# Axial attention with a pair bias and three long convolutions on one core: the pair bias turned on TensorE, in place of a store to DRAM and a load back

## The chip, the cores and the metric

One core of one Trainium2 chip. The metric is device microseconds of one execution. The kernel before was run three times: 1480.96, 1482.87 and 1488.83 us, median 1482.87 us. The profile shown here is of one further execution that took 1484.51 us.

## The reference

An input x of 64 channels, each 256 x 256, goes through four layers. Layer 0 is row-wise attention over each channel: eight heads of 32 columns, a bias `pb` that comes from a pair tensor of 256 x 256 x 128 and is the same for all 64 channels, then a residual and a layer norm. Layers 1 to 3 are long convolutions with a separable filter, which a small sine network makes.

```python
def _L0_conv_ref(msa, pair, Wq, bq, Wk, bk, Wv, bv, Wpb, bpb, Wo, bo, gamma, beta):
    q = (msa @ Wq + bq).reshape(B, N, L, H, Hd)      # k, v likewise
    scores = jnp.einsum('bnihd,bnjhd->bnhij', q, k) / jnp.sqrt(jnp.float32(Hd))
    pb = jnp.transpose(pair @ Wpb + bpb, (0, 3, 1, 2))
    scores = scores + pb[:, None]
    attn = jax.nn.softmax(scores, axis=-1)
    attn_out = jnp.einsum('bnhij,bnjhd->bnihd', attn, v).reshape(B, N, L, D)
    attn_out = attn_out @ Wo + bo
    x = msa + attn_out
    mu = jnp.mean(x, axis=-1, keepdims=True)
    var = jnp.var(x, axis=-1, keepdims=True)
    return (x - mu) * jax.lax.rsqrt(var + EPS) * gamma + beta

def _L1_conv_ref(x, z, Xw1, ..., bias, L):           # layers 2 and 3 likewise
    hx = _implicit_filter(z, Xw1, ..., t, deltas)     # three sine layers, then a decay
    hy = _implicit_filter(z, Yw1, ..., t, deltas)
    k = jnp.transpose(jnp.einsum('ijk,imk->ijmk', hx, hy)[0], (2, 0, 1))
    y = jnp.fft.irfft2(rfft2(x) * rfft2(k) / fft_size)[..., :L, :L]
    return y + x * bias[:, None, None]
```

## The kernel before

Every engine has its own program, written out by hand, and the engines meet at semaphores. Stage one prepares what all channels share; then a loop runs over the 64 channels, software-pipelined, with a few channels in flight at a time: PE order in `step` of the tensor block, and a `step` on each of the other engines. The loop is not touched by the change.

Stage one does three things at once.

- The filters. `filter_layer(stage)` on PE, a chain of vector instructions on DVE, `sine(stage)` on ACT, three times; then DVE makes `taps`, ACT stores them to `filters_dram`. After the taps, DVE splits the weights W into a high and a low half (`WS`).
- The pair bias. The pair tensor (32 MB) is laid out by the host as 128 partitions (its 128 columns) by 65536 positions. SP loads it in 16 chunks of 2 MB (16 rows i of 256 columns j) into two buffers, `pair_sb[0]` and `pair_sb[1]`; the first two loads wait for nothing, and each later one waits on `pb_mm` until PE has multiplied what was in that buffer (`load_pairs`). For a chunk PE makes eight products (`pair_chunk`, L387): 512 positions each, four of them beside each other on 32 output partitions of one PSUM bank. The even chunks use both `T_bank`, the odd ones `A_bank[1]` and `C_bank[1]`. ACT adds the bias and copies the two banks to `pb_stage` (L562), then issues four stores to `pb_dram` in DRAM (L569), 32 KB each. There the eight heads lie apart; SP loads them back into `PB`, with query rows on the partitions: the first half of the rows after chunk 7 (`load_pb`, 1024 KB), 96 rows after chunk 13, the last 32 rows after chunk 15. DVE waits for all three before its first row maxima (`pb_loaded`).
- Channel 0's first steps. Once the weights and the first channel are split, PE projects q and k of channel 0 (`project_T`), then v (`values(0)`), and q of channel 1 (`next_q(1)`). DVE splits q and k into `QKS`, which DMAs spread into `STACK`, four pieces of four DMAs: pieces 0 and 1 from ACT's queue, pieces 2 and 3 from SP's queue after the loads of `PB`.

The first row maxima on DVE (`maxima(0, 0)`, L769, which reads `PB`) begin the loop; the exponentials on ACT (`exps`, L612) follow them. Before these ACT runs one exponential of nothing, `exp_first` (L605), to load the table of functions early.

Of the kernel before, what the change touches and what calls it, by code (L numbers as in the profile page):

```python
# [18 lines left out]
L = 256  # L19
D = 256  # L20
P = 128
B = L // P
H = 8
HD = D // H
Q = H // 4
C_PAIR = 128
# [6 lines left out]
PI_BELOW = 3.1415925  # L33
PAIR_ROWS = 16


def build(nc, x, xT, pairT, w, wpb, bpb, bcol, brow, zT, w1, w2, fbias, decay, ident, cbias, out):
    fp32 = mybir.dt.float32
# [6 lines left out]
    filters_dram = nc.dram_tensor("filters_dram", (LAYERS, P, PAD), fp32, kind="Internal").ap()  # L45
    pb_dram = nc.dram_tensor("pb_dram", (H, L, L), fp32, kind="Internal").ap()

    with ExitStack() as ctx:
        def sb(name, shape, dtype=fp32):
            return ctx.enter_context(nc.sbuf_tensor(name, shape, dtype))  # L50
# [4 lines left out]
        def sem(name):  # L55
            return ctx.enter_context(nc.semaphore(name))
# [22 lines left out]

        pair_sb = [sb(f"pair_sb{u}", [P, PAIR_ROWS * L]) for u in range(2)]  # L80
        pb_stage = [sb(f"pb_stage{u}", [P, 2, 512]) for u in range(2)]
        PB = sb("PB", [P, H, B, L])
# [33 lines left out]

        PAIR_BANKS = (T_bank, (A_bank[1], C_bank[1]))

# [12 lines left out]
        pb_copied = sem("pb_copied")  # L131
        pb_stored = [sem("pb_stored0"), sem("pb_stored1")]
        pb_loaded = sem("pb_loaded")
        xt_loaded = sem("xt_loaded")
# [120 lines left out]
        def _(sp):  # L255
            def load_pair(u, chunk):
                sp.dma_start(pair_sb[u][:, :], pairT[:, bass.ds(chunk * (PAIR_ROWS * L), PAIR_ROWS * L)])\
# [24 lines left out]

            def load_pairs(g):

                for u in range(2):
                    sp.wait_ge(pb_mm, 2 * g + (u + 1))
                    load_pair(u, 2 * g + (u + 2))

            def load_pb(b, first, rows, chunks):

                for u in range(2):
                    sp.wait_ge(pb_stored[u], 64 * (chunks // 2))
                src = bass.AP(tensor=pb_dram.tensor, offset=pb_dram.offset + (b * P + first) * L,
                              ap=[[L, rows], [L * L, H], [1, L]])
                sp.dma_start(PB[first:first + rows, :, b, :], src).then_inc(pb_loaded, 16)

            CHUNKS = L // PAIR_ROWS
            half, late = CHUNKS // 4 + 1, CHUNKS // 2 - 1
            load_pairs(0)
            sp.wait_ge(xts_ready, 2)  # L300
            load_xt(1)
            with sp.Fori(1, half) as g:
                load_pairs(g)
            load_pb(0, 0, P, CHUNKS // 2)
            with sp.Fori(half, late) as g:
                load_pairs(g)
            load_pb(1, 0, P - 2 * PAIR_ROWS, CHUNKS - 2)
            load_pb(1, P - 2 * PAIR_ROWS, 2 * PAIR_ROWS, CHUNKS)

            stack(sp, 0, 2)  # L310
# [53 lines left out]
        def _(pe):  # L364
# [13 lines left out]

            def pair_chunk(g, first):
                for u in range(2):  # L380
                    pe.wait_ge(pair_loaded[u], 16 * g + 16)
                    if not first:
                        pe.wait_ge(pb_copied, 4 * g + (2 * u - 2))
                    for k in range(2):
                        for c in range(4):
                            run = 4 * k + c
                            last = nc.tensor.matmul(PAIR_BANKS[u][k][32 * c:32 * c + 32, :], wpb_sb[:, :],  # L387
                                                    pair_sb[u][:, 512 * run:512 * (run + 1)], start=True, stop=True)
                    last.then_inc(pb_mm, 1)

            pe.wait_ge(filt_loaded, 16 * 5)
            filter_layer(0)
            pe.wait_ge(wpb_loaded, 32)
            for stage in range(1, 4):
                pair_chunk(stage - 1, stage == 1)
                filter_layer(stage)
            pair_chunk(3, False)

# [105 lines left out]


            values(0)
            next_q(1)
            with pe.Fori(4, L // PAIR_ROWS // 2) as g:
                pair_chunk(g, False)
            pe.wait_ge(pb_copied, 2 * (L // PAIR_ROWS))  # L510

# [37 lines left out]
        def _(act):  # L549
# [5 lines left out]

            def pair_chunk(g, first):
                for u in range(2):
                    act.wait_ge(pb_mm, 2 * g + (u + 1))
                    if not first:
                        act.wait_ge(pb_stored[u], 64 * g)  # L560
                    for k in range(2):
                        nc.scalar.activation(pb_stage[u][:, k, :], PAIR_BANKS[u][k][:, :], ACT.Identity,  # L562
                                             bias=bpb_sb[:, 0:1]).then_inc(pb_copied, 1)
                    act.wait_ge(pb_copied, 4 * g + (2 * u + 2))
                    for c in range(4):
                        dst = bass.AP(tensor=pb_dram.tensor,
                                      offset=pb_dram.offset + (2 * g + u) * (PAIR_ROWS * L) + c * 512,
                                      ap=[[L * L, H], [4 * 512, 2], [1, 512]])
                        act.dma_start(dst, pb_stage[u][32 * c:32 * c + H, :, :]).then_inc(pb_stored[u], 16)  # L569

            act.wait_ge(wpb_loaded, 32)
            for stage in range(3):
                sine(stage)
                pair_chunk(stage, stage == 0)

# [4 lines left out]
            nc.scalar.mul(bq_scaled[:, :], bcol_sb[:, 0, :], SCALE).then_inc(bq_ready, 1)  # L580
            pair_chunk(3, False)

# [16 lines left out]
            copy_k(0)  # L599
            pair_chunk(4, False)  # L600
            stack(act, 0, 0)
            stack(act, 0, 1)
            with act.Fori(5, L // PAIR_ROWS // 2) as g:
                pair_chunk(g, False)
            nc.scalar.activation(exp_first[:, :], bpb_sb[:, :], ACT.Exp)  # L605
# [67 lines left out]
        def _(dve):  # L673
# [63 lines left out]
            split_low(0, 1)  # L737
            dve.wait_ge(pb_loaded, 16 * 3)

# [287 lines left out]
```

## Time and profile before

| | |
|---|---|
| median of 3 runs | 1482.87 us (1480.96 to 1488.83) |
| profiled execution: its own time | 1484.51 us |
| profiled execution: span from first to last instruction | 1482.7 us |
| PE busy | 1393.0 us (94%) |
| DVE busy | 1192.3 us (80%) |
| POOL busy | 1061.4 us (72%) |
| ACT busy | 1032.2 us (70%) |
| HBM read, written | 122.09 MB, 19.46 MB |

The shares are averages over two stages with different limits. The page's view of the span in 40 slices of 37 us shows them: in the first four slices PE is busy four to eight tenths, POOL hardly, and the DMA engines eight or nine tenths; from slice five on PE is at nine or more until the end. A share of DMA is the mean over the core's 16 DMA engines; some short stretches read a little over 1.

### The profile page before, as it was taken

The numbers are of one execution on the slowest core, as the hardware profiler recorded it, in microseconds if no ns is written. First come the engines' busy times: TensorE is split into PE (matmuls) and PEld (weight loads), VectorE is DVE, ScalarE is ACT, GpSimd is POOL, SyncE is SP. The second block draws the span as 40 slices with busy tenths as digits, with TensorE's granted clock in tenths as the row PEclk, the third lists the DMA queues.
The fourth block names the chain that finished last, engine by engine and source line by source line (L and its number), as shares of the span: only waits on it lengthen the run. The fifth ranks groups of instructions, "written<-read, shape, count | busy, mean of one in ns | idle before, by whom it ended". The sixth has DMA issues, their size and how long they took to land.

```text
span 1482.7 us, 46410 instructions
## 1 busy us (share of the span) xinstructions
PE 1393.0 (94%) x11952; PEld 1233.5 (83%) x11952; DVE 1192.3 (80%) x4129; ACT 1032.2 (70%) x3303; POOL 1061.4 (72%) x1733
## 2 busy tenths in 40 slices
PE   4545899999999999999999999999999999999997
PEld 1203799999999999999999999999999999999986
DVE  3302788888888888888888888888888888888884
ACT  1215777777777777777777877777777777777772
POOL 0001677878778887878778787787877888787874
PEclk8857999999999999999999999999999999999999
DMA  9888688778887888888888888988888898988883
GB/s 355 346 297 222 142 188 182 171 177 176 186 174 172 178 175 184 174 171 181 181 184 168 175 178 176 186 171 178 176 180 180 171 180 175 185 172 172 181 168 65
DMA packets 187237, 276.10 MB, mean 186 GB/s; under 512 B 24145, under 2 KB 126417, under 8 KB 185169
## 3 DMA queue, kind: packets, MB, share of 16 engines
q1 hardware_dynamic: 184672, 272.13, 82.4%
q10 hardware_dynamic: 2544, 3.74, 0.8%
q8 instruction: 9, 0.15, 0.0%
q14 instruction: 12, 0.09, 0.0%
HBM read 122.09 MB, written 19.46 MB: 95 GB/s over the span
## 4 chain that ended last, share of the span: by engine, by line
PE 90%; DMA 6%; SPq 1%; issue 1%; DVE 1%; ACT 0%; POOL 0%; ACTq 0%; DVEq 0%; POOLq 0%
PE T_bank L436 15%; PE C_bank L200 11%; PE C_bank L210 9%; PE S_bank L412 9%; PE A_bank L453 8%; PE A_bank L465 6%; PE A_bank L424 6%; PE A_bank L231 6%; PE C_bank L202 6%; PE C_bank L231 6%; PE C_bank L215 6%; DMA pair_sb<-in_pairT 6%; PE A_bank L387 1%; PE C_bank L387 1%; SPq L242 1%
## 5 line engine op out<-in xcount | busy, mean ns | idle before, releaser
L920 POOL TENSOR_SCALAR PR<-PR,inv_sum 128x256 f32<-128x256 f32 x1024 | 545.9, 547 | 326.1 <-DVE inv_sum L778 317.2
L612 ACT ACTIVATE PR<-PR,neg_max 128x256 f32<-128x256 f32 x1024 | 511.4, 507 | 9.2 <-DVE neg_max L769 9.2
L769 DVE CUSTOM_DVE_ANT_0 PR<-S_bank,PB 128x256 f32<-128x256 f32 x1024 | 385.1, 417 | 164.9 <-PE S_bank L412 93.1
L436 PE MATMUL T_bank<-ident_sb,PR 128*128 128x128 f32 x2048 | 291.2, 275 | 3.5 <-POOL PR L920 3.5
L626 ACT COPY PT<-T_bank 128x512 f32<-128x512 f32 x384 | 213.6, 591 | 108.3 <-PE T_bank L436 103.2
L210 PE MATMUL C_bank<-TYS,US 128*128 128x256 f32 x1152 | 264.2, 318 | 2.9 <-ACT U L641 2.9
L436 PEld LDWEIGHTS T_bank<-ident_sb,PR 128*128 128x128 f32 x2048 | 230.2, 141 | 31.2 <-POOL PR L920 29.9
L412 PE MATMUL S_bank<-STACK 128*128 128x256 f32 x1024 | 224.5, 311 | 11.5 <-DVE neg_max L769 8.4
L200 PE MATMUL C_bank<-TP,X 128*128 128x256 f32 x768 | 230.6, 382 | 4.1 <-issue 2.3
L640 ACT CAST US<-C_bank 128x256 fp32r<-128x256 f32 x192 | 71.2, 371 | 207.7 <-PE C_bank L202 207.7
L612 ACT ACTIVATION_READ_ACCUMULATOR PR<-PR,neg_max 128x1 f32 x1024 | 198.8, 194 | 0.0
L412 PEld LDWEIGHTS S_bank<-STACK 128*128 128x128 f32 x1024 | 151.6, 191 | 39.7 <-DVE neg_max L769 24.7
L210 PEld LDWEIGHTS C_bank<-TYS,US 128*128 128x128 f32 x1152 | 175.6, 190 | 4.1 <-ACT U L641 4.1
L202 PEld LDWEIGHTS C_bank<-TP,X 128*128 128x128 f32 x768 | 146.5, 191 | 20.0
L202 PE MATMUL C_bank<-TP,X 128*128 128x128 f32 x768 | 148.0, 275 | 0.0
L215 PE MATMUL C_bank<-TP,U 128*128 128x128 f32 x768 | 146.9, 272 | 0.0
L909 POOL TENSOR_TENSOR TYS<-TP,TYS 128x256 fp32r<-128x256 f32 x192 | 141.6, 737 | 5.7
L453 PE MATMUL A_bank<-PT,V 128*32 128x256 f32 x2048 | 137.0, 385 | 0.5 <-issue 0.5
L928 POOL TENSOR_TENSOR XR<-XR,brow_sb 128x256 f32<-128x256 f32 x128 | 128.6, 1024 | 0.0
L200 PEld LDWEIGHTS C_bank<-TP,X 128*128 128x128 f32 x768 | 117.7, 192 | 5.2 <-issue 5.2
L729 DVE TENSOR_TENSOR QKS<-QK,QKS 128x512 fp32r<-128x512 f32 x128 | 119.2, 931 | 2.2
L215 PEld LDWEIGHTS C_bank<-TP,U 128*128 128x128 f32 x768 | 117.6, 189 | 0.0
(64 smaller groups left out, 2352.2 us busy)
## 6 DMA issues: line engine op xcount, KB each, us to landing
STACK<-QKS SPq DMA_DIRECT2D x1016, 128.0 KB, 3.2
TP<-filters_dram SPq DMA_DIRECT2D x192, 256.0 KB, 4.9
pair_sb<-in_pairT SPq DMA_DIRECT2D x16, 2048.0 KB, 10.0
XT<-in_xT SPq DMA_DIRECT2D x64, 256.0 KB, 3.5
XR<-in_x SPq DMA_DIRECT2D x64, 256.0 KB, 3.9
out<-OUT SPq DMA_DIRECT2D x64, 256.0 KB, 4.8
pb_dram<-pb_stage ACTq DMA_DIRECT2D x64, 32.0 KB
W<-in_w SPq DMA_DIRECT2D x4, 256.0 KB, 12.9
```

Source lines behind the costliest of these rows:

```text
L200: nc.tensor.matmul(psum[:, cols], lhs[:, 0, m * P:(m + 1) * P], tile[:, ::-1], start=True, stop=False)
L202: last = nc.tensor.matmul(psum[:, m * L + P:(m + 1) * L], lhs[:, 1, m * P:(m + 1) * P], tile[:, :P - 1:-1], start=False, stop=True)
L210: return nc.tensor.matmul(psum[:, m * L:(m + 1) * L], US[:, up, m * P:(m + 1) * P], TYS[:, layer, tp, ::-1], start=start, stop=stop)
L215: nc.tensor.matmul(psum[:, m * L + P:(m + 1) * L], U[:, m * P:(m + 1) * P], TP[:, layer, 1, :P - 1:-1], start=False, stop=False)
L231: last = nc.tensor.matmul(psum[:, m * L:(m + 1) * L], WS[:, which, wp, k, m * P:(m + 1) * P], XTS[:, xp, k, :], start=(i + k == 0), stop=( ...
L412: last = nc.tensor.matmul(S_bank[h % 2][:, b * L:(b + 1) * L], STACK[:, h // 2, 0, h % 2, b * P:(b + 1) * P], STACK[:, h // 2, 1, h % 2, : ...
L436: last = nc.tensor.transpose(T_bank[h % 2][:, j * L + b * P:j * L + (b + 1) * P], PR[:, h, b, j * P:(j + 1) * P], ident_sb[:, :])
L453: last = nc.tensor.matmul(A_bank[1][32 * c:32 * c + 32, q * L:(q + 1) * L], V[:, j, HD * h:HD * (h + 1)], PT[:, h, j, :], start=(j == 0), ...
L612: nc.scalar.activation(PR[:, h, b, :], PR[:, h, b, :], ACT.Exp, bias=neg_max[:, h, b:b + 1], scale=-1.0, accum_out=row_sum[:, h, b:b + 1]) ...
L626: nc.scalar.copy(PT[:, h, :, :], T_bank[h % 2][:, :]).then_inc((pt_even, pt_odd)[h % 2], 1)
L769: nc.vector.tensor_tensor_reduce(out=PR[:, h, b, :], in0=S_bank[h % 2][:, b * L:(b + 1) * L], in1=PB[:, h, b, :], scale=-1.0, scalar=3.0e3 ...
L920: nc.gpsimd.tensor_scalar(PR[:, h, b, :], PR[:, h, b, :], inv_sum[:, h, b:b + 1], 1.0, ALU.mult, ALU.mult).then_inc(norm_done, 1)
```

## The change

The pair tensor is laid out anew by the host: query rows innermost, so that a chunk of 2 MB now holds 32 columns j of one half of the query rows (128 rows i). A product of 512 positions is then four columns j by 128 rows. Each copy in `pb_stage`, 128 partitions by 512, is turned by PE: four transposes of 128 x 128 into `A_bank[1]` or `C_bank[1]`, after which the query rows lie on the partitions. ACT copies the 128 values per partition that are used (4 x 4 columns of 8 heads) into `PB` itself, at steps of 2 KB from head to head. `pb_dram`, its 64 stores and three loads are gone. All products now go through `T_bank`, and `pb_stage` is one buffer of two halves.

The order of stage one is new. PE and ACT have all 16 chunks written out, with the turn of a half one half behind its product. SP's loads wait, chunk by chunk, for the product of the chunk two before. All four pieces of `STACK` for channel 0 go to SP's queue. PE waits for all eight constants before its first product (the identity matrix is one of them). The filter steps stand after chunks 1, 3 and 6, the projections after chunk 9, `values(0)` after chunk 10, `next_q(1)` after chunk 11. DVE's wait for `PB` moves into `maxima(0, 0)`.

```diff
-        "pairT": a["L0_conv_pair"][0].transpose(2, 0, 1).reshape(C_PAIR, L * L),
+        "pairT": a["L0_conv_pair"][0].reshape(B, P, L, C_PAIR).transpose(3, 0, 2, 1).reshape(C_PAIR, L * L),
...
+            def next_pair(chunk):
+                sp.wait_ge(pb_mm, 2 * chunk - 2)
+                load_pair(chunk % 2, chunk)
+
+            for chunk in range(2, CHUNKS):
+                next_pair(chunk)
+                if chunk == 4:
+                    sp.wait_ge(xts_ready, 2)
+                    load_xt(1)
+                if chunk == CHUNKS - 4:
+                    stack(sp, 0, 0)
+                if chunk == CHUNKS - 3:
+                    stack(sp, 0, 1)
             stack(sp, 0, 2)
             stack(sp, 0, 3)
...
+            def pair_bias(chunk, k):
+
+                u = chunk % 2
+                if k == 0:
+                    pe.wait_ge(pair_loaded[u], 16 * (chunk // 2) + 16)
+                wait(pe, pb_copied, 2 * chunk + (k - 1))
+                for c in range(4):
+                    run = 4 * k + c
+                    last = nc.tensor.matmul(T_bank[k][32 * c:32 * c + 32, :], wpb_sb[:, :],
+                                            pair_sb[u][:, 512 * run:512 * (run + 1)], start=True, stop=True)
+                last.then_inc(pb_mm, 1)
+
+            def turn_bias(chunk, k):
+
+                if chunk < 0:
+                    return
+                pe.wait_ge(pb_copied, 2 * chunk + (k + 1))
+                wait(pe, pb_ready, 2 * chunk + (k - 1))
+                for t in range(4):
+                    last = nc.tensor.transpose(TURN_BANKS[k][:, t * P:(t + 1) * P],
+                                               pb_stage[:, k, t * P:(t + 1) * P], ident_sb[:, :])
+                last.then_inc(pb_turned, 1)
+
+            def pair_chunk(chunk):
+                pair_bias(chunk, 0)
+                turn_bias(chunk - 1, 1)
+                pair_bias(chunk, 1)
+                turn_bias(chunk, 0)
 
             pe.wait_ge(filt_loaded, 16 * 5)
             filter_layer(0)
             pe.wait_ge(wpb_loaded, 32)
+            pe.wait_ge(const_loaded, 16 * 8)
...
+            def turned(chunk, k):
+
+                if chunk < 0:
+                    return
+                act.wait_ge(pb_turned, 2 * chunk + (k + 1))
+                b, j = divmod(chunk * CHUNK_J + 16 * k, L)
+                nc.scalar.copy(PB[:, :, b, j:j + 16].rearrange("p h (c t) -> p t c h", c=4),
+                               TURN_BANKS[k][:, :].rearrange("p (t c e) -> p t c e", t=4, c=4)[:, :, :, 0:H])\
+                    .then_inc(pb_ready, 1)
...
-            dve.wait_ge(pb_loaded, 16 * 3)
...
+                    if isinstance(n, int) and n == 0 and h == 0:
+                        dve.wait_ge(pb_ready, (b + 1) * CHUNKS)
```

Three places show the order. First PE at the start of stage one, from its first product to the second filter step: of before, then of the change. `ident_sb` is the identity matrix, `hid` the filters' hidden layer.

```order
L387 MATMUL T_bank<-pair_sb,wpb_sb 32x512 [waits pair_loaded0,wpb_loaded]
L387 MATMUL T_bank<-pair_sb,wpb_sb 32x512 x7
L387 MATMUL A_bank<-pair_sb,wpb_sb 32x512 [waits pair_loaded1]
L387 MATMUL A_bank<-pair_sb,wpb_sb 32x512 x3
L387 MATMUL C_bank<-pair_sb,wpb_sb 32x512 x4
L375 MATMUL S_bank<-hid,w_sb 64x256 [waits filt_sin]
```

```order
L374 MATMUL T_bank<-pair_sb,wpb_sb 32x512 [waits pair_loaded0,const_loaded,wpb_loaded]
L374 MATMUL T_bank<-pair_sb,wpb_sb 32x512 x7
L385 MATMUL A_bank<-ident_sb,pb_stage 128x128 [waits pb_copied]
L385 MATMUL A_bank<-ident_sb,pb_stage 128x128 x3
L374 MATMUL T_bank<-pair_sb,wpb_sb 32x512 [waits pb_copied,pair_loaded1]
L374 MATMUL T_bank<-pair_sb,wpb_sb 32x512 x3
L385 MATMUL C_bank<-ident_sb,pb_stage 128x128 [waits pb_copied]
L385 MATMUL C_bank<-ident_sb,pb_stage 128x128 x3
L374 MATMUL T_bank<-pair_sb,wpb_sb 32x512 [waits pb_copied]
L374 MATMUL T_bank<-pair_sb,wpb_sb 32x512 x3
L385 MATMUL A_bank<-ident_sb,pb_stage 128x128 [waits pb_ready,pb_copied]
...
L362 MATMUL S_bank<-hid,w_sb 64x256 [waits filt_sin]
```

The first product now waits for the constants too, and between the products of two chunks stand turns that wait for ACT's copy; the second filter step comes behind all of them.

Second, ACT at the end of stage one, for the last chunk of before and the last rows of the change.

```order
L562 ACTIVATE pb_stage<-A_bank,bpb_sb 128x512 [waits pb_stored1,pb_mm]
L562 ACTIVATE pb_stage<-C_bank,bpb_sb 128x512
...
L569 ISA [waits pb_copied]
L569 DMA pb_dram<-pb_stage 8x2x512
...
L605 ACT_TABLE_LOAD
L605 ACTIVATE exp_first<-bpb_sb 128x1
L612 ACTIVATE PR,row_sum<-PR,neg_max 128x256 [waits max_done] x4
```

```order
L575 ACTIVATE pb_stage<-T_bank,bpb_sb 128x512 [waits pb_mm]
L584 COPY PB<-C_bank 128x4x4x8 [waits pb_turned]
L575 ACTIVATE pb_stage<-T_bank,bpb_sb 128x512 [waits pb_mm]
L584 COPY PB<-A_bank 128x4x4x8 [waits pb_turned]
L584 COPY PB<-C_bank 128x4x4x8 [waits pb_turned]
L635 ACT_TABLE_LOAD
L635 ACTIVATE exp_first<-bpb_sb 128x1
L642 ACTIVATE PR,row_sum<-PR,neg_max 128x256 [waits max_done] x4
```

The stores have gone, and the load of the table now stands right behind the last copy into `PB`.

Third, SP's queue at the end of the pair loads, of the change (before, loads of `PB` stood at this place, and pieces 0 and 1 of `STACK` were on ACT).

```order
L258 DMA pair_sb<-in_pairT 128x4096 [waits pb_mm] x8
L243 DMA STACK<-QKS 32x2x512 [waits qks_step]
L243 DMA STACK<-QKS 32x1024
L243 DMA STACK<-QKS 32x2x512 x2
L258 DMA pair_sb<-in_pairT 128x4096 [waits pb_mm]
L243 DMA STACK<-QKS 32x2x512 [waits qks_step]
L243 DMA STACK<-QKS 32x1024
L243 DMA STACK<-QKS 32x2x512 x2
L258 DMA pair_sb<-in_pairT 128x4096 [waits pb_mm] x2
```

The loads of chunks 13 and 14 are queued behind four DMAs of `STACK` each, which wait for DVE's split of q and k.

## Rows read from the trace of the kernel before

**Rows 1.** Stretches: us, busy us (count) by engine, PEclk, DMA share, GB/s.

```profile
24.00:28.00 4.00, 0.00 (x0) 0.00 (x0) 3.90 (x4) 0.00 (x0) 1.86 (x2) 0.50 1.01 431
...
72.00:76.00 4.00, 3.31 (x20) 1.88 (x24) 0.00 (x0) 0.00 (x0) 0.64 (x1) 0.77 0.12 49
76.00:80.00 4.00, 3.57 (x28) 0.76 (x20) 0.00 (x0) 1.27 (x2) 0.00 (x0) 0.80 0.28 66
...
96.00:100.00 4.00, 0.06 (x4) 0.00 (x0) 0.00 (x0) 1.27 (x2) 0.00 (x0) 0.50 1.14 248
...
180.00:1440.00 1260.00, 1260.00 (x11070) 1154.26 (x11069) 1108.46 (x3893) 955.23 (x3100) 1008.00 (x1640) 1.00 0.85 177
```

**Rows 2.** Chain of waits in order of time: start us, length us, what.

```profile
34.37 1.07 PE A_bank L387 x8
...
46.46 1.94 PE A_bank L387 x8
48.40 1.75 PE C_bank L387 x8
...
60.16 1.62 PE A_bank L387 x8
...
79.79 12.59 DMA pair_sb<-in_pairT
...
96.26 15.40 DMA pair_sb<-in_pairT
...
115.52 8.37 DMA pair_sb<-in_pairT
...
123.94 1.07 PE A_bank L387 x8
125.00 0.90 PE C_bank L387 x8
...
126.51 0.69 ACT pb_stage L562
...
134.97 1.10 ACT PR L612 x4
...
138.07 2.56 PE A_bank L231 x12
140.63 0.85 PE T_bank L436 x4
...
177.66 1.37 PE A_bank L231 x12
179.03 0.44 PE T_bank L436 x4
```

**Rows 3.** Tile `pair_sb`, first 130 us: its 16 loads, from issue to landing.

```profile
DMA to landing us min/median/max: 7.5/10.0/17.0
```

**Rows 4.** DMA issues, first 220 us: queue, count, KB each, median us to landing.

```profile
PB<-pb_dram SPq DMA_DIRECT2D x1, 1024.0 KB, 20.9
STACK<-QKS ACTq DMA_DIRECT2D x8, 128.0 KB, 10.0
...
filters_dram<-taps ACTq DMA_DIRECT2D x3, 192.0 KB, 11.9
...
brow_sb<-in_brow SPq DMA_DIRECT2D x1, 384.0 KB, 7.3
```

**Rows 5.** Timelines of SP and ACT: start us, us, engine, line, what.

```profile
14.83 0.46 SPq L278 DMA_DIRECT2D brow_sb<-in_brow  x1
...
83.66 5.39 ACTq L242 DMA_DIRECT2D STACK<-QKS  x8
...
129.12 1.28 ACT L605 ACT_TABLE_LOAD   x1 [1.92 <-issue]
130.41 0.20 ACT L605 ACTIVATE exp_first<-bpb_sb 128x1 f32<-128x1 f32 x1
```

**Rows 6.** The page, part 5: a copy of PSUM on ACT (busy us, mean ns).

```profile
L626 ACT COPY PT<-T_bank 128x512 f32<-128x512 f32 x384 | 213.6, 591 | 108.3 <-PE T_bank L436 103.2
```

More of the change, by code:

```diff
@@ L78, in build @@
         taps = sb("taps", [P, LAYERS, PAD])
-        pair_sb = [sb(f"pair_sb{u}", [P, PAIR_ROWS * L]) for u in range(2)]
-        pb_stage = [sb(f"pb_stage{u}", [P, 2, 512]) for u in range(2)]
+        pair_sb = [sb(f"pair_sb{u}", [P, CHUNK]) for u in range(2)]
+        pb_stage = sb("pb_stage", [P, 2, 512])
         PB = sb("PB", [P, H, B, L])
@@ L256, in load_pair @@
             def load_pair(u, chunk):
-                sp.dma_start(pair_sb[u][:, :], pairT[:, bass.ds(chunk * (PAIR_ROWS * L), PAIR_ROWS * L)])\
+                sp.dma_start(pair_sb[u][:, :], pairT[:, chunk * CHUNK:(chunk + 1) * CHUNK])\
                     .then_inc(pair_loaded[u], 16)
@@ L281, in _ @@
             load_x(0)
[L283 to L308, printed above, removed]
+            def next_pair(chunk):
[10 more added lines that the diff above has]
+                    stack(sp, 0, 1)
             stack(sp, 0, 2)
@@ L376, in filter_layer @@
                 last.then_inc(filt_mm, 1)
[L379 to L389, printed above, removed]
+            def pair_bias(chunk, k):
[22 more added lines that the diff above has]
+                turn_bias(chunk, 0)
             pe.wait_ge(filt_loaded, 16 * 5)
@@ L393, in _ @@
             pe.wait_ge(wpb_loaded, 32)
[L394 to L397, printed above, removed]
+            pe.wait_ge(const_loaded, 16 * 8)
+            pair_chunk(0)
+            pair_chunk(1)
+            filter_layer(1)
+            pair_chunk(2)
+            pair_chunk(3)
+            filter_layer(2)
+            pair_chunk(4)
+            pair_chunk(5)
+            pair_chunk(6)
+            filter_layer(3)
+            pair_chunk(7)
+            pair_chunk(8)
+            pair_chunk(9)
             pe.wait_ge(xts_ready, 2)
@@ L503, in conv @@
                     split_toeplitz_product(C_bank[1], layer, 3 * m + (layer + 1), c_done)
+            pair_chunk(10)
             values(0)
+            pair_chunk(11)
             next_q(1)
-            with pe.Fori(4, L // PAIR_ROWS // 2) as g:
-                pair_chunk(g, False)
-            pe.wait_ge(pb_copied, 2 * (L // PAIR_ROWS))
+            for chunk in range(12, CHUNKS):
+                pair_chunk(chunk)
+            turn_bias(CHUNKS - 1, 1)
             def step(n):
@@ L553, in sine @@
                 nc.scalar.activation(hid[:, :, :], arg[:, :, :], ACT.Sin).then_inc(filt_sin, 1)
[L556 to L569, printed above, removed]
@@ L571, in _, with pair_bias @@
-            act.wait_ge(wpb_loaded, 32)
-            for stage in range(3):
-                sine(stage)
-                pair_chunk(stage, stage == 0)
+            def pair_bias(chunk, k):
+                act.wait_ge(pb_mm, 2 * chunk + (k + 1))
+                nc.scalar.activation(pb_stage[:, k, :], T_bank[k][:, :], ACT.Identity,
+                                     bias=bpb_sb[:, 0:1]).then_inc(pb_copied, 1)
+            def turned(chunk, k):
[6 more added lines that the diff above has]
+                    .then_inc(pb_ready, 1)
@@ new lines, in pair_chunk @@
+            def pair_chunk(chunk):
+                pair_bias(chunk, 0)
+                turned(chunk - 1, 1)
+                pair_bias(chunk, 1)
+                turned(chunk, 0)
+            act.wait_ge(wpb_loaded, 32)
+            sine(0)
+            pair_chunk(0)
+            pair_chunk(1)
+            pair_chunk(2)
+            sine(1)
+            pair_chunk(3)
+            pair_chunk(4)
+            pair_chunk(5)
+            sine(2)
+            pair_chunk(6)
+            pair_chunk(7)
@@ L599, in _ @@
             copy_k(0)
[L600 to L604, printed above, removed]
+            for chunk in range(10, CHUNKS):
+                pair_chunk(chunk)
+            turned(CHUNKS - 1, 1)
             nc.scalar.activation(exp_first[:, :], bpb_sb[:, :], ACT.Exp)
```

14 lines of the change are left out of this document (8 added, 6 removed).

## The prediction

> **What bounds the kernel now.** I read the stretches first. From 180 to 1440 us PE is busy 1260.00 of 1260.00 us at the full granted clock, 2.4 GHz [rows 1]: the loop over the channels is bound by PE, and the change touches nothing in it. The first 135 us are another matter: the chain of waits there is pair loads and little else, and it leaves stage one with the first exponentials at 134.97 [rows 2]. So the change is worth what it takes from these 134.97 us, no more.
>
> How stage one's time comes about is read from the same two views. While pair loads alone run, the DMA engines move 431 GB/s [rows 1], which is 4.9 us for a chunk of 2.1 MB; a load alone takes at least 7.5 us from issue to landing [rows 3], 8.37 us for the last one [rows 2]. A buffer is loaded, multiplied, loaded again, and two buffers take turns. Where only the small stores of the bias are in the way, a buffer comes round in 12.1 us (34.37 to 46.46, where PE begins as a load lands) and 13.7 us (46.46 to 60.16), at the end in 12.2 us (111.70 to 123.94, where the landing at 111.70 is 96.26 + 15.40) [rows 2]: 6.05 to 6.85 us a chunk. In between it is worse. From 72 to 80 us the DMA engines stand nearly idle, at shares of 0.12 and 0.28 [rows 1]: PE, in its order, does the projections and their waits ahead of the chunk. Then loads of 12.59 and 15.40 us follow [rows 2], while the engines are full but move only 248 GB/s [rows 1]: the first load of `PB`, 1024 KB that took 20.9 us, and eight DMAs of `STACK` run beside them [rows 4]. From chunk 3's landing at 34.4 to chunk 15's at 123.9 [rows 2] that is 7.5 us a chunk.
>
> **The change, part by part.**
>
> *The start loses.* PE's first product now waits for all constants. The last of them, `brow_sb`, is issued at 14.83 [rows 5] and lands 7.3 us later [rows 4]: 22.1, where before the first products were done by then. Behind that wait on PE are the products of chunks 0 and 1, hence the loads of 2 and 3, and the second filter step. A chunk's products cost 1.94 + 1.75 = 3.7 us at 1.2 GHz and 1.07 + 0.90 = 2.0 us at 2.4 GHz; four transposes, taken from those of the loop, 0.85 and 0.44 us [rows 2]. PE has stood still, so it starts at 1.2 GHz: chunk 2's load goes out at 22.1 + 3.7 = 25.8 and lands 7.5 us on, at 33.3. Chunk 1 follows with two turns between, at 25.8 + 3.7 + 1.7 = 31.2 if the clock stays low, 29 if it rises; 30 taken. Chunk 3 lands 8.4 us later, at 38.4. That is 4 us later than before. The filter chain comes some 12 us later too, but its readers wait until after chunk 9 or 15, so the pair stream covers that.
>
> *The stream gains.* The stores and loads of `PB` are gone, and the projections stand where PE has other chunks' loads under way. A buffer's round is then load + first half's product + one turn + second half's product + SP's issue: 7.5 + 1.07 + 0.44 + 0.90 + 0.1 = 10.0 us at 2.4 GHz, 8.4 + 1.94 + 0.85 + 1.75 + 0.1 = 13.0 us at 1.2 GHz, so 5.0 to 6.5 us a chunk. PE's own work per chunk, with both turns, is 2.9 or 5.4 us, under the period at either clock. I take 5.8, the middle: the nearest measured rounds are 6.05 and 6.1 a chunk, which had stores in the way but no turn. Twelve chunks: 69.6 us. To that come bytes that are not pair: 1.0 MB of `STACK` and 0.6 MB of filters [rows 4], 3.7 us at 431 GB/s, and three projections of 1.37 to 2.56 us each [rows 2], both partly in the gaps of the stream: 3 us taken, 0 to 6 the bounds. SP's four `STACK` issues ahead of chunks 13 and 14 are 4 x 0.67 = 2.7 us each time (eight took 5.39 [rows 5]), within a chunk's period. Chunk 15 lands at 38.4 + 69.6 + 3 = 111.0 instead of 123.9.
>
> The Trainium skill (DMA: Bandwidth & Descriptors, "Where 436 GB/s comes from") says that between HBM and SBUF a core's share of HBM binds, at some 358 GB/s. By it a chunk could not take under an estimated 5.9 us, twelve would be 70.3 us, and the fast rival below would fall away. The 431 GB/s of rows 1 speaks against it.
>
> *The tail gains.* Before, 11.0 us lie between the last landing (123.9) and the exponentials (134.97): products, bias, stores, a load, maxima. Now: 1.07 + 0.44 + 0.90 for the products with a turn between, 0.69 for ACT's bias copy [rows 2], 0.44 and about 0.2 of drain for the last turn, some 0.3 for ACT's copy into `PB`, then the table load, 1.28 [rows 5], with the empty exponential 1.5 [rows 5], which before lay under the store. The maxima need less than that. Sum 5.6 us at 2.4 GHz, 8.1 at 1.2 GHz; 6.8 taken. The copy into `PB` is new: 128 values per partition with steps of 2 KB. From below it is free, from above I put the 591 ns of a 512-wide copy [rows 6]; the 0.3 is taken nearer the low end since it has a quarter of the values.
>
> So the exponentials start at 111.0 + 6.8 = 117.8: 17.2 us earlier.
>
> *The ramp.* Before, PE had idled and met channel 0 at half clock: twelve projection matmuls took 2.56 us instead of 1.37, four transposes 0.85 instead of 0.44 [rows 2]. Now it comes from steady work. Gain 0 to 2.6 us; 1 taken.
>
> Sum: 17.2 + 1 = 18 us from the profiled execution's 1484.5, which is 1.6 over the median of the runs: 1466 against that execution, **1465** against the median.
>
> **The rivals.**
>
> *PE stays at 1.2 GHz* (chance 0.13). Short bursts with waits between: many products before ran so [rows 2]. For it: nothing in the change fills the waits. Against: with the turns PE would be busy 5.4 of 6.2 us. Then first landings 39.7, twelve chunks of 6.2, 4 for the rest, tail 8.1: 126.2, a gain of 8.8 and none in the ramp: 1475, on the edge of what can be told.
>
> *The stream runs at its fastest* (0.10): 38 + 12 x 5.0 + 1 + 5.6 = 104.6, gain 30 with 1 to 2 of the ramp: 1453. Against: it needs the full clock from the start and no inserted work in the way.
>
> *The transfer was the bound anyway* (0.08). If chunks still come at 6.9 us, the slower of the two quiet rounds, because PE waits for ACT and ACT for PE between halves: 38.4 + 82.8 + 3 + 6.8 = 131.0, gain 4: 1479. Then the change does not do what it says, and only the tail is left.
>
> *The copies into `PB` are slow* (0.03): the way to a slower kernel. Two per chunk stand on ACT beside two bias copies of 0.69 us, in a ring with PE. Slower by over 0.5% means exponentials after 142.4, a pace of (142.4 - 38.4 - 6.8) / 12 = 8.1 us, so copies of (8.1 - 1.4) / 2 = 3.4 us. At 4 us each: 9.4 us a chunk, some 161 us in all, 1509. Against: 591 ns for four times the values [rows 6]; each value would have to cost 27 ns instead of 1.15. The Trainium skill (SBUF — State Buffer, "Specifications (TRN2)") says that SBUF wants at least two hits in a line of 16 bytes, and that every crossing to a new line costs; here each value is on a line of its own. No run here shows that price.
>
> **How the numbers follow.** Forecast 0.66, the rivals as given. A measurement of this kernel can tell about 0.5%, 7.4 us, from no change: the line is at 1475.5. Faster: 0.66 + 0.10 + 0.07, half of the low clock: 0.83. Same: its other half and the bound that stays, 0.06 + 0.08 = 0.14. Slower: 0.03. The forecast's bounds are 5.4 to 6.2 us a chunk and 0 to 6 for the rest: 1457 to 1473. The range takes in the low clock and most of the fast case: 1455 to 1476.
>
> **What would show it.** Right: PE's first product at about 22; chunk landings 5 to 6.2 us apart from chunk 4 on, with DMA shares near 0.9 and no hole at the projections; chunk 15 landing near 111; copies into `PB` of 0.2 to 0.4 us; exponentials 5.6 to 8 us after the last landing, behind the table load; from there to the end the time of before, less 0 to 3 us. Wrong: PE waiting on ACT between halves, loads issued late because SP waits for q and k, copies over 1 us, or a loop that takes longer than before.

## The result and the profile after

The changed kernel takes 1476.34 us (median of 19 runs, 1472.79 to 1479.27), the kernel before in the same runs 1483.13 (1480.28 to 1488.83): a ratio of 0.9952, 95% interval 0.9944 to 0.9960. That is 6.8 us faster, just inside the 0.5% (7.4 us) that the prediction called no change; the forecast was 18 us and 1465, and 1476.34 lies 0.3 us above the range. The profiled execution took 1476.33 us with a span of 1474.5, against 1484.51 and 1482.7 before: 8.2 us, and the working below divides those.

The stretches (us, busy us and count of PE, PEld, DVE, ACT, POOL, then PEclk, DMA share, GB/s) that answer to [rows 1]:

```profile
24.00:28.00 4.00, 4.00 (x24) 1.26 (x20) 0.00 (x0) 1.38 (x3) 1.90 (x2) 1.00 0.00 2
72.00:76.00 4.00, 4.00 (x21) 0.95 (x13) 0.00 (x0) 1.07 (x2) 0.00 (x0) 0.57 0.92 292
76.00:80.00 4.00, 1.63 (x16) 0.60 (x12) 0.00 (x0) 0.95 (x2) 0.00 (x0) 0.86 0.91 323
96.00:100.00 4.00, 1.53 (x10) 0.62 (x11) 0.00 (x0) 0.34 (x1) 0.00 (x0) 0.92 1.03 283
180.00:1440.00 1260.00, 1259.85 (x11066) 1153.98 (x11065) 1107.40 (x3899) 956.50 (x3108) 1007.18 (x1645) 1.00 0.84 177
```

The loop is as before. The hole at 72 to 80 us is filled; another has opened at 24 to 28, where the DMA engines wait for PE's late start. But look at the last two columns: in the three later stretches the DMA engines are at shares of 0.91 to 1.03 and move 283 to 323 GB/s, not 431. A full share at a low rate is the first sign of what went wrong.

The chain of waits of the changed kernel (start us, length us, what), answering to [rows 2]:

```profile
16.55 6.81 DMA brow_sb<-in_brow
23.44 3.64 PE T_bank L374 x16
...
30.60 8.74 DMA pair_sb<-in_pairT
39.38 1.07 PE T_bank L374 x8
...
42.09 10.08 DMA pair_sb<-in_pairT
...
54.93 9.96 DMA pair_sb<-in_pairT
...
67.64 11.31 DMA pair_sb<-in_pairT
79.00 1.94 PE T_bank L374 x8
...
93.73 12.43 DMA pair_sb<-in_pairT
106.21 1.93 PE T_bank L374 x8
...
110.45 11.18 DMA pair_sb<-in_pairT
121.68 1.93 PE T_bank L374 x8
```

Chunk 3 lands at 39.38, chunk 15 at 121.68: 82.3 us for twelve chunks, where the prediction had 72.6. The chain is still pair loads, and they are long. SP's wait for q and k did not hold them up: the load of chunk 13, behind four DMAs of `STACK`, went out at 93.73, as PE ended with chunk 11. The tile `pair_sb`, as [rows 3]:

```profile
its engine sat idle before it (us, times) until:
  DMA pair_sb<-in_pairT: 59.7, 24
...
  ACT pb_stage L575: 2.3, 7
...
DMA to landing us min/median/max: 7.3/9.8/14.6
```

The loads' median time is hardly changed, though no store or load of `PB` is left. What runs beside the loads instead is read from the DMA issues of the stretch 79 to 122 us, as [rows 4]:

```profile
DMA packets 1870, 14.01 MB, mean 326 GB/s; under 512 B 318, under 2 KB 327, under 8 KB 1131
...
pair_sb<-in_pairT SPq DMA_DIRECT2D x5, 2048.0 KB, 10.2
STACK<-QKS SPq DMA_DIRECT2D x16, 128.0 KB, 9.0
TP<-filters_dram SPq DMA_DIRECT2D x3, 256.0 KB, 8.1
XT<-in_xT SPq DMA_DIRECT2D x1, 256.0 KB, 9.8
```

Sixteen DMAs of `STACK`, not the eight that [rows 4] show on ACT's queue: the other eight stood on SP's queue behind the last loads and now fall beside them.

The end of stage one on ACT (timeline), as [rows 5, 6]:

```profile
127.21 0.39 ACT L584 COPY PB<-A_bank 128x128 f32<-128x128 f32 x1
128.02 0.39 ACT L584 COPY PB<-C_bank 128x128 f32<-128x128 f32 x1 [0.42 <-PE C_bank L385]
128.43 1.28 ACT L635 ACT_TABLE_LOAD   x1
129.72 0.20 ACT L635 ACTIVATE exp_first<-bpb_sb 128x1 f32<-128x1 f32 x1
129.83 0.49 ACT L642 ACTIVATE PR<-PR,neg_max 128x256 f32<-128x256 f32 x1
```

The copies into `PB` cost 0.39 us, within the bounds of the prediction. The exponentials start at 129.83 instead of 134.97; from there to the end it is 1344.7 us instead of 1347.7.

So the 18.2 us of the forecast became 8.2: start +1.0 (chunk 3 at 39.38 for 38.4), stream +9.7, tail +1.35 (8.15 us for 6.8), ramp -2.0 (3.0 gained for 1). The stream is the miss. Two theories stood at the start: **the round** (two buffers can't keep the queue full, so each load's latency and each product count) and **the transfers** (the bytes set the pace whatever the buffers do).

### The profile page after: what moved, and what is told of

Its sections match the earlier page's. It is cut to its first block, busy times and chain, and to the rows that moved or that the text cites. A ratio compares the mean times of both kernels' runs of the same rounds, so it can differ in the third digit from the quotient of the medians.

```text
span 1474.5 us, 46519 instructions
## 1 busy us (share of the span) xinstructions
PE 1408.3 (96%) x12080; PEld 1245.5 (84%) x12080; DVE 1190.1 (81%) x4129; ACT 1043.0 (71%) x3335; POOL 1057.5 (72%) x1733
## 3 DMA queue, kind: packets, MB, share of 16 engines
q1 hardware_dynamic: 183152, 271.08, 82.3%
## 4 chain that ended last, share of the span: by engine, by line
PE 91%; DMA 5%; SPq 2%; DVE 1%; issue 1%; ACT 0%; POOL 0%; ACTq 0%; DVEq 0%; POOLq 0%
PE T_bank L450 16%; PE C_bank L201 11%; PE C_bank L211 9%; PE S_bank L426 9%; PE A_bank L467 8%; PE A_bank L479 6%; PE A_bank L438 6%; PE A_bank L232 6%; PE C_bank L203 6%; PE C_bank L216 6%; PE C_bank L232 6%; DMA pair_sb<-in_pairT 4%; PE T_bank L374 2%; SPq L243 1%; SPq L278 1%
## 5 line engine op out<-in xcount | busy, mean ns | idle before, releaser
L642 ACT ACTIVATION_READ_ACCUMULATOR PR<-PR,neg_max 128x1 f32 x1024 | 201.9, 197 | 0.0
```

Source lines behind the costliest of these rows:

```text
L642: nc.scalar.activation(PR[:, h, b, :], PR[:, h, b, :], ACT.Exp, bias=neg_max[:, h, b:b + 1], scale=-1.0, accum_out=row_sum[:, h, b:b + 1]) ...
```

## The experiments

Ratios are to the kernel before in the same runs, with 95% intervals. "Landing" is PE's start on a chunk that it waited for; where PE was late, it is the semaphore's last step. The code is shortened: indices, shapes and names of helpers are left out.

**Four buffers.** `PR` and `PT`, idle in stage one, serve as third and fourth pair buffer; VectorE (DVE) then waits for all of `PB` before it writes `PR`.

```
-  pair_sb = [sb(...) for u in range(2)]
+  pair_bufs = [pair_own[0], pair_own[1], PR, PT]
-  sp.wait_ge(pb_mm, 2 * chunk - 2)
+  wait(sp, pb_mm, 2 * (chunk - 4) + 2)
-  dve.wait_ge(pb_ready, (b + 1) * CHUNKS)
+  dve.wait_ge(pb_ready, 2 * CHUNKS)
```

> The changed kernel, with four buffers for the pair loads instead of two (the tiles PR and PT, which stage one does not use, serve as the third and fourth); nothing else moves, except that DVE waits for all of PB before its first maxima. Theory A, the two-buffer round sets the pace (a load cannot go out before its own buffer is multiplied, so the DMA engines run dry and start again from idle once a round): the hole at 22 to 28 us closes, chunks land 5.0 to 5.5 us apart in place of 6.9, chunk 15 lands at 98 to 102 us, exponentials at about 106, execution 20 to 25 us under the changed kernel. Theory B, the DMA engines cannot deliver a chunk faster than some 6.3 us however many loads are queued: only the hole closes, chunk 15 lands at 107 to 110 us, execution 11 to 14 us under the changed kernel, with a DMA share near 1 throughout.

1462.23 us, 0.9873 (0.9856 to 0.9889). Its stretches:

```profile
20.00:40.00 20.00, 15.65 (x106) 5.89 (x108) 6.18 (x9) 8.05 (x16) 1.89 (x2) 0.96 1.03 421
40.00:60.00 20.00, 17.47 (x129) 6.59 (x126) 10.98 (x14) 8.66 (x19) 0.00 (x0) 0.96 1.01 428
60.00:80.00 20.00, 18.01 (x131) 10.12 (x132) 2.24 (x4) 9.53 (x20) 1.89 (x2) 0.91 1.00 402
80.00:100.00 20.00, 12.99 (x80) 4.77 (x78) 0.00 (x0) 5.35 (x11) 0.00 (x0) 0.83 1.02 346
```

Same share, more bytes: 421 to 428 GB/s, chunks 4.9 to 5.4 us apart (one 6.0), until `STACK` comes and the last four take 6.5 to 8.6 each. Chunk 15 lands at 103.5, a little later than expected, exponentials at 110.8. The profiled execution was the fastest of the four, 1456.2 us. Depth is worth 12 us by the ratios and 14 by the medians: that is the time that the expectation gave to its theory B, but the pace and the landing are those of A. Transfers alone did not set the old pace. The Trainium skill (DMA: Bandwidth & Descriptors, "Where 436 GB/s comes from") puts the limit from HBM at some 358 GB/s a core. The 428 here, for 20 us on end with one core at work, lies above it, and the measurement decides.

**The start.** The identity is loaded ahead of the pair tensor on a semaphore of its own, so that PE need not wait for all constants.

```
+  sp.dma_start(ident_sb[:, :], ident).then_inc(ident_loaded, 16)
   load_pair(0, 0)
-  pe.wait_ge(const_loaded, 16 * 8)
+  pe.wait_ge(ident_loaded, 16)
```

> The changed kernel, with the identity matrix loaded ahead of the first pair load on a semaphore of its own, so that PE's first product does not wait for the other seven constants. Theory: the wait for the constants costs the stream what the DMA engines stand idle at 22 to 28 us. First product at 12 to 13 us, chunk 3 lands at 31 to 33 instead of 39.3, the pace after it is unchanged (6.5 to 7 us), execution 6 to 8 us under the changed kernel. Rival: the filter chain or the projections hold the stream instead, and the time gained at the start is lost at a wait before chunk 10; execution within 2 us of the changed kernel.

1470.9 us, 0.9915 (0.9883 to 0.9946). PE's first product starts at 12.44 instead of 23.44; chunk 3 lands 5.7 us earlier, but chunk 15 only 3.5 (118.2). Where the other 2.2 went was not separated. By the medians the change is worth some 5 us, less than the 6 to 8 expected; its interval just touches that of the changed kernel.

**Turns twice.** Each turn's four transposes are issued twice; the second writes the same values.

```
-  for t in range(4):
+  for t in (0, 1, 2, 3, 0, 1, 2, 3):
```

> The changed kernel, with each turn's four transposes issued twice into the same place (the result is the same). If the buffer's round sets the pace, one more turn of 0.6 us at 2.4 GHz or 1.05 at 1.2 GHz between the two products of a chunk makes the pace 0.3 to 0.5 us a chunk longer: execution 4 to 6 us over the changed kernel. If the DMA engines' rate sets it, 0 to 1 us. If the half clock of PE is what the round loses most by, the denser work lifts the clock, products of 1.94 us become rare, and the execution is even or a little faster.

1478.34 us, 0.9970 (0.9957 to 0.9982). In the profile the exponentials come at 134.7, 4.9 later, while the medians lie 2.0 apart and the intervals overlap; that execution was the slowest of the ten. So the profile speaks for PE's time in the round, and the times can't tell it from nothing.

**Half of `STACK` late.** Its pieces 2 and 3 and the Toeplitz loads (`TP`, the filters) wait for the last chunk's products.

```
+  sp.wait_ge(pb_mm, 2 * CHUNKS)
   stack(sp, 0, 2)
   stack(sp, 0, 3)
```

> The changed kernel, with pieces 2 and 3 of STACK and the three Toeplitz loads held back until the last product. Theory: these DMAs run beside chunk 15's load and stretch it (11.2 us from issue to landing): without them it takes 8 to 9 us and the exponentials begin 2 to 3 us earlier, near 127.5; the pieces then come 7 to 9 us later, and the ramp gives the 3 us back that it had gained over the kernel before: execution even to 2 us over the changed kernel. Rival: they are queued behind the load and do not touch it; exponentials unchanged at 129.8, execution 3 us over the changed kernel.

1476.14 us, 0.9963 (0.9949 to 0.9977), no different from the changed kernel. Its chain:

```profile
111.02 7.42 DMA pair_sb<-in_pairT
...
128.03 3.10 DMA STACK<-QKS
...
136.09 7.27 DMA STACK<-QKS
```

The last load takes 7.42 instead of 11.18 us and the exponentials come 3.8 earlier, then the ramp waits for `STACK`. Contention with `STACK` is real; moving it merely moves the wait.

**The kernel before with four buffers.** Way through DRAM and order kept, the rolled loops written out.

```
-  pair_sb = [sb(...) for u in range(2)]
+  pair_bufs = [pair_own[0], pair_own[1], PR, PT]
-  sp.wait_ge(pb_mm, 2 * g + (u + 1))
+  wait(sp, pb_mm, chunk - 4 + 1)
```

> The kernel before, its way through DRAM and its order of stage one kept, with four pair buffers (the halves of two big tiles that are idle in stage one serve as third and fourth; the rolled loops over the chunks are written out). Theory A (the round of two buffers held the stream of both kernels, so the turn on PE was never what counted): the last chunk lands at 104 to 109 us instead of 123.9, the exponentials follow 11 us later as now, at 115 to 120, and the time is 1463 to 1470 us, faster than the changed kernel; the rest of the distance to the four-buffer version of the changed kernel (1462) is what the turn on PE is worth by itself, 1 to 8 us. Rival (the stores and their two stage buffers hold the stream of the kernel before): pace 5.7 to 6.9 a chunk, exponentials at 123 to 133, 1474 to 1482 us.

1480.74 us, 0.9983 (0.9972 to 0.9994): the rival was right. The loads themselves gained, chunk 15 lands at 111.7 instead of 123.9, but the exponentials start at 132.8, only 2.2 us earlier. Its chain:

```profile
38.52 13.47 DMA pb_dram<-pb_stage
...
54.37 12.00 DMA pb_dram<-pb_stage
...
84.00 11.40 DMA pb_dram<-pb_stage
...
97.80 15.28 DMA pb_dram<-pb_stage
...
125.24 3.48 DMA pb_dram<-pb_stage
```

Once loads no longer wait, the stores do: 32 KB each, they share the engines with two to four loads of 2 MB and take 11 to 15 us (the last one, with no load left, 3.5), and ACT can't refill its two stage buffers until they have landed. With these two stage buffers the way through DRAM keeps the depth from paying; more stage buffers were not tried.

**The old order.** The changed kernel with sines after every second chunk, the projections behind chunk 7, and two of the four pieces of `STACK` on ACT's queue, as before.

```
   pair_chunk(7)
-  pair_chunk(8)
-  pair_chunk(9)
...
-  pair_chunk(10)
   values(0)
-  pair_chunk(11)
   next_q(1)
-  for chunk in range(12, CHUNKS):
+  for chunk in range(8, CHUNKS):
```

> The changed kernel with the order of stage one of the kernel before (sines after every second chunk, projections all after chunk 7, two of the four stacking steps on ScalarE's queue). Theory A (the round load plus products sets the pace whatever stands between; the order moves only where PE is away): last chunk lands 0 to 4 us later than the 121.7 of the changed kernel, exponentials at 130 to 134, 1476 to 1481 us. Rival (all that was gained came from the new order, and the turn on PE gave nothing): exponentials at 134 to 138, 1481 to 1486 us, no different from the kernel before. Other rival (the order cost something): below 1474.

1481.43 us, 0.9990 (0.9976 to 1.0005). The first exponential on ACT:

```profile
137.24 0.49 ACT L636 ACTIVATE PR<-PR,neg_max 128x256 f32<-128x256 f32 x1
```

The rival was right. From chunk 3's landing to chunk 15's it is 91.1 us, where the kernel before had 89.6. With two buffers and the old order, the rest of the change, the later start included, gives nothing that can be told; the new order, with `STACK`'s new queue, gives the 5 us. These two were not divided.

**Four buffers and the old order.** The two edits together. The cut shows PE's part.

```
+  pair_bufs = [pair_own[0], pair_own[1], PR, PT]
...
   values(0)
-  pair_chunk(11)
   next_q(1)
-  for chunk in range(12, CHUNKS):
+  for chunk in range(8, CHUNKS):
```

> The changed kernel with four pair buffers and with the order of stage one of the kernel before: the turn on PE is then all that divides it from the kernel before with four buffers (1480.7 us). Theory A (with depth, PE's being away no longer stops the transfers, so the order counts for little, and the turn lets the depth pay): exponentials at 110 to 117, 1461 to 1468 us. Rival (the new order is what lets the depth pay): 1472 to 1481 us.

1467.47 us, 0.9896 (0.9877 to 0.9915). The time is as expected, the exponentials (122.8) later: while PE is away for the projections even four buffers fill up (DMA share 0.03 from 80 to 84 us). Side by side:

| bias by | order | two buffers | four buffers |
|---|---|---|---|
| way through DRAM | old | 1483.1 | 1480.7 |
| turn on PE | old | 1481.4 | 1467.5 |
| turn on PE | new | 1476.3 | 1462.2 |

These are medians in us, not all from the same set of runs. In the old order the turn, with the late start that comes with it, is worth 2 us with two buffers (the interval takes in no change) and 13 with four. The new order is worth 5 us with two; with four it is 5 by the medians and 3 by the ratios, whose intervals overlap.

**Halves.** Each load is cut in two of 1 MB that come free one by one, in the space of the same two buffers.

```
-  sp.dma_start(pair_sb[u][:, :], ...)
+  for k in range(2):
+      wait(sp, pb_mm, 2 * chunk + (k - 3))
+      sp.dma_start(pair_sb[u][:, k * HALF_C:(k + 1) * HALF_C], ...)
```

> The changed kernel with each pair load cut in two of 1 MB that come free one by one, in the space of the same two buffers, so that three halves are always on their way while one is multiplied. Theory A (what is missing is a load on the queue, not space): a round of four halves is then bound by the transfers, 4.9 to 5.3 us a chunk as with four buffers, last chunk at 101 to 107, exponentials at 108 to 115, 1458 to 1466 us. Rival (twice the issues and half the packet size cost what they give): pace 6.2 to 7, 1472 to 1480 us.

1463.48 us, 0.9869 (0.9846 to 0.9891), as good as four buffers without their space. Its stretches:

```profile
60.00:80.00 20.00, 15.80 (x126) 8.47 (x128) 3.88 (x5) 8.84 (x21) 1.40 (x2) 1.00 1.02 422
80.00:100.00 20.00, 12.96 (x72) 5.15 (x64) 0.00 (x0) 5.47 (x12) 0.48 (x1) 0.68 1.03 292
```

422 GB/s while the pair stream is alone, 292 beside `STACK`; the last chunk's second half lands at 110.7, later than expected. What was missing is a load waiting on the queue, not room.

**The round by itself.** 60 extra pair loads (8, four times 10, and 12; the 52 of the expectation is a slip) run ahead of everything, nothing multiplied; VectorE fills of chosen width stand for the products.

```
+  for depth, loads, columns in ((1, 8, 64), (2, 10, 64), (2, 10, 1536),
+                                (2, 10, 3072), (2, 10, 4096), (4, 12, 3072)):
+      for c in range(loads):
+          dve.wait_ge(probe_landed[c % depth], landed[c % depth])
+          nc.vector.memset(probe_wait[:, 0:columns], 0.0).then_inc(probe_done, 1)
...
+          sp.wait_ge(probe_done, base + c - depth + 1)
+          sp.dma_start(probe_bufs[c % depth], pairT[:, c * CHUNK:(c + 1) * CHUNK])
```

> The changed kernel with 52 extra pair loads ahead of everything, nothing else running beside them and nothing multiplied: 8 alone (each issued when the one before has landed), then 10 in each of four groups with two buffers, released by a VectorE fill of 64, 1536, 3072 or 4096 columns after the landing (0.06, 1.4, 2.7, 3.6 us, the fill in place of the products), then 12 with four buffers and 2.7 us. The data isn't used; the time is longer by all of it. Theory A1 (the round as the prediction reckoned it, a load on a dry queue costing 7.5 us and on a full one 4.9): lone loads 7.4 to 7.8 us, pace with two buffers the larger of 4.9 and half of 7.7 plus the fill: 4.9, 4.9, 5.2, 5.7 us; with four buffers 4.9. Theory A2 (a queue that runs nearly dry slows its own transfers, with nobody beside it): pace 5.5 to 7 us where the fill is 2.7 and 3.6, though 4.9 where it is 0.06 and with four buffers. Theory C (the slow transfers of the changed kernel came from other traffic or from TensorE's reads): as A1.

VectorE's timeline; a fill starts as its load lands, so distances between starts are the pace:

```profile
8.07 0.11 DVE L734 MEMSET PB<- 128x64 f32 x1 [8.07 <-DMA pair_sb<-in_pairT]
...
60.64 0.11 DVE L734 MEMSET PB<- 128x64 f32 x1 [7.55 <-DMA pair_sb<-in_pairT]
...
112.12 0.11 DVE L734 MEMSET PB<- 128x64 f32 x1 [4.78 <-DMA pair_sb<-in_pairT]
...
178.41 2.62 DVE L734 MEMSET PB<- 128x3072 f32 x1 [7.95 <-DMA pair_sb<-in_pairT]
...
226.36 2.62 DVE L734 MEMSET PB<- 128x3072 f32 x1 [2.87 <-DMA pair_sb<-in_pairT]
...
237.16 3.47 DVE L734 MEMSET PB<- 128x4096 f32 x1 [8.18 <-DMA pair_sb<-in_pairT]
...
290.19 3.47 DVE L734 MEMSET PB<- 128x4096 f32 x1 [2.29 <-DMA pair_sb<-in_pairT]
...
355.58 2.62 DVE L734 MEMSET PB<- 128x3072 f32 x1 [2.26 <-DMA PT<-in_pairT]
```

Lone loads come every (60.64 - 8.07) / 7 = 7.51 us. With two buffers the pace is 4.89 at a fill of 0.11, 5.45 at 1.34, (226.36 - 178.41) / 9 = 5.33 at 2.62, and (290.19 - 237.16) / 9 = 5.89 at 3.47; with four it is 4.89 at 2.62. So the round costs by itself what the prediction reckoned, within 0.6 us. It is not quite as simple, though: the three wider fills lie 0.1 to 0.55 above what A1 gave, the pace at a fill of 1.34 is slower than at 2.62, and 5.89 falls in the range of A2 as well. In the changed kernel PE releases a buffer 2.7 to 4.3 us after its landing (34.52 to 37.17 for chunk 2, 57.75 to 61.98 for chunk 6), 3.5 in the mean: the probe says 5.9 a chunk. Twelve are 70.7 us, and 11.6 of the 82.3 remain.

Those are looked for in the DMA records of the changed kernel, packet by packet, between the landings of chunks 3 and 15 (the last column is busy time over 16 engines):

```
kind                      packets   ns each   us on 16 engines
pair, 16 KB                1524       707       67.4
STACK, 2 KB                 653       139        5.7
STACK, 4 KB                 120       288        2.2
filters stored, 1.5 KB      384        65        1.6
XT, 1 KB                    256        46        0.7
semaphores, 4 B             471        12        0.4
```

Other transfers hold the engines for 10.6 us, where the prediction put 3.

**All of `STACK` late.** The test of that: two buffers, all four stacking steps held back behind the last products.

```
-  if chunk == CHUNKS - 4: stack(sp, 0, 0)
-  if chunk == CHUNKS - 3: stack(sp, 0, 1)
-  stack(sp, 0, 2); stack(sp, 0, 3)
+  sp.wait_ge(pb_mm, 2 * CHUNKS)
+  for c in range(4): stack(sp, 0, c)
```

> The changed kernel, two buffers, with all four stacking steps held back until the last chunk's second product, so that of the 10.6 us for which other transfers hold the 16 DMA engines between the landings of chunks 3 and 15, the 7.9 us of the stacking (653 packets of 2 KB at 139 ns, 120 of 4 KB at 288 ns) are gone. Theory T (the stream's missing 8 us are the other transfers, which the prediction put at 3 us; the round itself runs as reckoned, 5.9 a chunk): last chunk lands at 113 to 115.5 instead of 121.7, its load takes 7.4 to 8.5 us. Theory A2 (the round of two buffers is slow by itself; stacking sits in its gaps): 119 to 122. The time is no measure here: the first scores now wait for the stacking, so exponentials at 120 to 125 and 1470 to 1480 us.

1476.00 us, 0.9955 (0.9943 to 0.9968). Its chain:

```profile
76.53 8.70 DMA pair_sb<-in_pairT
...
87.98 9.91 DMA pair_sb<-in_pairT
...
101.60 8.57 DMA pair_sb<-in_pairT
```

From 93.7 us on the changed kernel's chain had loads of 12.43 and 11.18; here the longest is 9.91. PE is still busy with chunk 14 as chunk 15 lands and takes it at 116.0; the landing itself is at 115.9, 5.7 us earlier than in the changed kernel, though chunk 3 landed 0.8 later. That is 0.4 us behind what theory T gave, and its load takes 9.8 us where T gave 7.4 to 8.5; it is 3 us ahead of A2. Between the landings of chunks 3 and 15 it is 75.8 us instead of 82.3: 6.5 of the 7.9 us of stacking were on the path. The exponentials (124.9) and the end then wait for `STACK`, as expected.

**All that helped, together.** Four buffers, identity first, the exponential's table loaded ahead of chunk 10, and `STACK` behind the last load's issue.

```
+  pair_bufs = [pair_own[0], pair_own[1], PR, PT]
+  sp.dma_start(ident_sb[:, :], ident).then_inc(ident_loaded, 16)
   copy_k(0)
+  nc.scalar.activation(exp_first[:, :], bpb_sb[:, :], ACT.Exp)
   for chunk in range(2, CHUNKS): next_pair(chunk)
+  for c in range(4): stack(sp, 0, c)
```

> Four pair buffers, the identity loaded ahead of the pair tensor, the table load of the exponential moved ahead of chunk 10, and all four stacking steps and the Toeplitz loads behind the last pair load. Theory A (stream, start, contention at the end and tail add up): first product at 12.4, last chunk lands at 92 to 98 us instead of 103.5, exponentials 6 to 7 us later at 98 to 105, and 0 to 3 us of it given back in the ramp: 1446 to 1456 us. Rival (the stream is already at the transfer's rate and what is moved lands in the ramp): exponentials earlier but the end not, 1458 to 1464 us as with four buffers alone.

1452.4 us (1451.05 to 1453.85), 0.9791 (0.9770 to 0.9811): 24 us faster than the changed kernel, the best of these. One of its stretches, and the first exponential on ACT:

```profile
40.00:60.00 20.00, 14.23 (x112) 5.36 (x108) 9.91 (x13) 8.59 (x18) 0.00 (x0) 1.00 1.01 429
```

```profile
104.27 0.51 ACT L643 ACTIVATE PR<-PR,neg_max 128x256 f32<-128x256 f32 x1 [0.50 <-DVE neg_max L801]
```

The stream runs at 429 GB/s, chunk 15 lands at 97.6, and the maxima, not a table load, release the exponentials.

## Why the prediction was wrong

*What bounds the kernel* held: from 180 to 1440 us PE is busy 1259.85 of 1260 us, for 1260.00 before, and the gain is in stage one and the ramp.

*The start* held: 23.44 for 22.1, chunk 2 at 34.52 for 33.3, chunk 3 at 39.38 for 38.4.

*The stream* failed, at one term: "bytes that are not pair", "3 us taken, 0 to 6 the bounds". It was 10.6. The term was wrong twice. It counted 1.0 MB of `STACK`, the eight DMAs of [rows 4] on ACT's queue, where sixteen, 2 MB, now start before the last landing. And it priced them at 431 GB/s, the rate of the pair loads: a `STACK` packet of 2 KB takes 139 ns on its engine, 14.7 bytes a ns, while a pair packet takes 611 ns when nothing disturbs it, 26.8 a ns. The 248 GB/s of [rows 1] did not show that rate plainly, as the load of `PB` held the engines longer in that stretch, 2.6 us of the 4, than `STACK`, 1.4. Nor were there many gaps to hide in: packets held the engines for 78 of the 82.3 us. Counted so, the term accounts for 7.6 of the 9.7 us; by the run with all of `STACK` late (6.5 us gone, and at most 2.7 left for the other transfers) for some 6. The projections, the term's other part, held PE back by 0.6 us at chunk 10 (landed at 85.83, begun at 86.47) and 0.2 at chunk 11.

*The pace* of 5.8 was nearly right: (82.3 - 10.6) / 12 = 5.98, which is 2.1 us over twelve chunks; the probe gives 5.9, the run with `STACK` late (75.8 - 2.7) / 12 = 6.1. Why the loads of the kernel are some 0.1 to 0.2 slower than the probe's, and a part of the pair packets slow (707 ns in the mean), was not separated.

*The tail* ended at the far bound, 8.15 of 5.6 to 8.1: PE had waited 4 us for the last chunk and did it at 1.2 GHz (1.93 us for eight products). *The ramp* gave 3.0, a little over its bound of 2.6, although its first projections still ran partly slow, 2.00 us where [rows 2] have 2.56 and 1.37; what else it gained was not looked for.

*The rivals.* "The transfer was the bound anyway" was priced at exponentials at 131.0 and 1479, and 129.8 and 1476 came; but its mechanism, PE waiting for ACT between halves, did not: ahead of the products, PE and its weight loads idled 59.7 us for pair loads and 2.3 for ACT's copies. The right time for the wrong reason. "PE stays at 1.2 GHz" came true in part: eight products took 1.94 us at 79.00 and 1.93 at 106.21 and 121.68, but 1.07 at 39.38. On the chain a chunk with its turn took 4.1 us at 79.00 and 4.2 at 106.21, for 2.7 at 39.38, so the low clock cost 3 us there, and more in the tail. The copies into `PB` were never slow. The fastest stream came only in kernels with another load always on the queue. The times of two rivals, 1475 and 1453, are reckoned from the profiled execution, that of the forecast from the median, 1.6 us lower; nothing hangs on it.

*The attribution* was not made. The prediction put the stream's gain down to the missing stores and to the new place of the projections together; with two buffers the order of stage one made all of the gain that can be told. The turn's own worth lay in what it permits: without stores, a deeper queue pays.

## What to carry to other kernels

Add up the time for which every transfer holds the DMA engines, at the rate that a trace shows for its own kind, before crediting a stream with the rate of its largest; a full DMA share at a low rate meant here that slower transfers or restarts were in the way. With two buffers that were released whole, load latency and compute added up in a round; cutting the loads in halves that are released apart keeps one on the queue in the same space, and gave here what twice the space gave. A change that removes a rival wait may show its worth only when the next limit is lifted too, so try the two together before judging either.

## What the runs showed of the hardware

- A load that starts on an idle queue begins slowly: in the probe, of a lone load's 128 packets of 16 KB 13 to 24 took over 800 ns, all among the first 32 to start, where the median is 611; a load that follows another without a gap had none. It makes 5.4 us of engine time instead of 4.9.
- `STACK` goes from SBUF to SBUF, and its 2 KB packets moved at about half the rate of 16 KB ones from HBM (139 ns and 611). Packet size alone is not the reason: its 4 KB packets were no faster a byte (288 ns), and the 1 KB packets of `XT`, from HBM, took 46 ns, 22 bytes a ns. The Trainium skill (DMA: Bandwidth & Descriptors, "Why small descriptors are slow (HBM only)") says that transfers within SBUF don't suffer the penalty of small descriptors. The trace agrees in so far as the 2 KB and the 4 KB packets moved 14 to 15 bytes a ns alike. What makes `STACK` slow, both ends in SBUF or the 32 partitions on either side, was not tried.
- 32 KB stores that share the engines with two to four loads of 2 MB took 11 to 15 us to land, the last ones without such a load 3.5.
- Each copy of 128 values per partition, each 2 KB from the next, took ACT 0.37 to 0.40 us; a copy of 512 values in a row takes 0.59 [rows 6].
